# Token numbers that travel with the scattered rows, in the expert layers of a transformer stack on one core

## The edit

A row's token number becomes column 129 of the row and is scattered with it. GpSimd copies the numbers into that column at the start of the stage; for that the row buffer of the odd stages has a stride of 129. The second scatter, VectorE's computation of its places and the load of the owners go away. The loaded rows of a tile carry the owners, so the rows of tiles 0 and 1 are loaded too, the row buffers are a ring of five instead of three, and a row load waits for the result scatter that last used its buffer. Unused slots get spare places from two row buffers in HBM that are filled ahead by two copies, issued in the fourth stage; the store of zeros and the filling of the owners lists at the start of the program go away.

```diff
-        XN, XNr = zip(*[pair(f"xn{i}", [128, NT, 128]) for i in range(2)])
+        XN, XNr = zip(*[pair(f"xn{i}", [128, NT, 128 + i]) for i in range(2)])
...
-            slot, where = take("slot", 16).bitcast(U32), take("where", 16).bitcast(U32)
...
-            gr = [take("g", 256).rearrange("p (h n) -> p h n", h=2) for _ in range(3)]
+            gr = [take("g", 258).rearrange("p (h n) -> p h n", h=2) for _ in range(RING)]
...
-            Gd, Yd = ins["sorted_x"], ins["token_y"]
-            ids = ins["owners0" if n == 9 else "owners1"]
+            Gd, Yd = ins["sorted0" if n == 9 else "sorted1"], ins["token_y"]
...
-                            a = transpose(e, p[:, h * 128:(h + 1) * 128], gr[i % 3][:, h, :])
+                            a = transpose(e, p[:, h * 128:(h + 1) * 128], gr[i % RING][:, h, 0:128])
...
-                def places():
-                    chain(e.tensor_scalar(half, slf, 2.0 ** -7, None, ALU.mult))
-                    chain(e.tensor_tensor(cmp30, half.unsqueeze(2).to_broadcast([128, NT, 30]),
-                                          iota[:, 1:31].unsqueeze(1).to_broadcast([128, NT, 30]), ALU.is_ge))
-                    e.tensor_reduce(half, cmp30, X, ALU.add)
-                    chain(e.tensor_scalar(s30, slf, 30.0, None, ALU.mult))
-                    e.scalar_tensor_tensor(where, half, -3839.0, s30, ALU.mult, ALU.add).then_inc(*slot_set.tick(n, "place"))
...
                     elif s == "up":
                         up(i)
-                        if i == 0:
-                            places()
...
             def pool(q):
                 e = q.e
-                q.wait_ge(*zero_in.at())
+                e.tensor_copy(xn[:, :, 128].bitcast(U32), tokens[:, :]).then_inc(*steppool.tick())
+                q.wait_ge(*steppool.now())
+                q.wait_ge(*unsorted_in.at())
                 q.wait_ge(*slot_set.at(n))
                 for t in range(NT):
                     e.indirect_dma_start(Gd, bass.IndirectOffsetOnAxis(ap=slot[:, t:t + 1], axis=0), xn[:, t, :],
                                          None).then_inc(*sorted_in.land(n))
-                q.wait_ge(*slot_set.at(n, "place"))
-                for t in range(NT):
-                    e.indirect_dma_start(ids, bass.IndirectOffsetOnAxis(ap=where[:, t:t + 1], axis=0), tokens[:, t:t + 1],
-                                         None).then_inc(*ids_in.land(n))
-                q.wait_ge(*owner_in.at(n, "owner"))
                 for i in range(NTL):
+                    q.wait_ge(*(ids_in.at(n) if i < EARLY else g_load[i % 3].at(n, i)))
                     q.wait_ge(*l3_y.at(n, i, 0))
                     for h in range(2):
-                        e.indirect_dma_start(Yd, bass.IndirectOffsetOnAxis(ap=owner[:, 2 * i + h:2 * i + h + 1], axis=0),
+                        e.indirect_dma_start(Yd, bass.IndirectOffsetOnAxis(ap=gr[i % RING][:, h, 128:129].bitcast(U32), axis=0),
                                              yr[i % RING][:, h, :], None).then_inc(*y_land[i % RING].land(n, i))
...
                 def load_g(i):
                     if i >= EARLY + 3:
                         q.wait_ge(*dispatched.at(n, i - 3))
+                    if i >= RING:
+                        q.wait_ge(*y_land[i % RING].at(n, i - RING))
                     q.wait_ge(*sorted_in.at(n))
-                    e.dma_start(gr[i % 3], G2[i]).then_inc(*g_load[i % 3].land(n, i))
+                    e.dma_start(gr[i % RING], G2[i]).then_inc(*(ids_in.land(n) if i < EARLY else g_load[i % 3].land(n, i)))
...
                 load_g(EARLY + 1)
+                for i in range(EARLY):
+                    load_g(i)
                 for i in range(NTL):
...
-                    if i == 1:
-                        q.wait_ge(*ids_in.at(n))
-                        e.dma_start(owner, ids.rearrange("(p j) o -> p (j o)", p=128)).then_inc(*owner_in.land(n, "owner"))
...
         def pool_program(q):
-            q.e.memset(zeros, 0.0).then_inc(*zero_set.tick())
...
-            q.wait_ge(*zero_set.at())
-            e.dma_start(ins["sorted_x"].rearrange("(i p) n -> p i n", p=128), zeros.rearrange("p (i n) -> p i n", n=128)).then_inc(*zero_in.land())
             first_pre.sp(q)
-            e.dma_start(tokens[:, :], ins["token_ids"]).then_inc(*zero_in.land())
-            for o in ("owners0", "owners1"):
-                e.dma_start(*(z.rearrange("(p j) o -> p (j o)", p=128) for z in (ins[o], ins["spare_rows"]))).then_inc(*zero_in.land())
-            q.wait_ge(*zero_in.at())
             barrier(q, 0)
             for n, (s, nxt) in enumerate(stages):
                 s.sp(q)
+                if n == 3:
+                    e.dma_start(tokens[:, :], ins["token_ids"]).then_inc(*unsorted_in.land())
+                    for o in ("sorted0", "sorted1"):
+                        e.dma_start(*(z.rearrange("(p i) n -> p (i n)", p=128) for z in (ins[o], ins["unsorted"]))).then_inc(*unsorted_in.land())
```

More of the change, by code:

```diff
@@ L239, in norm_dve @@
                 for t in range(4 * c, 4 * c + 4):
-                    a = q.e.tensor_scalar(XN[m % 2][:, t, :], x[:, t, :], mv[:, t, 0:1], rs[:, t:t + 1], ALU.subtract, ALU.mult)
+                    a = q.e.tensor_scalar(XN[m % 2][:, t, 0:128], x[:, t, :], mv[:, t, 0:1], rs[:, t:t + 1], ALU.subtract, ALU.mult)
                 a.then_inc(*xn_vector.tick(m, c))
@@ L246, in norm_act @@
                 for t in range(4 * c, 4 * c + 4):
-                    a = q.e.activation(XN[m % 2][:, t, :], x[:, t, :], ACT.Identity, bias=nb[:, t:t + 1], scale=rs[:, t:t + 1])
+                    a = q.e.activation(XN[m % 2][:, t, 0:128], x[:, t, :], ACT.Identity, bias=nb[:, t:t + 1], scale=rs[:, t:t + 1])
                 a.then_inc(*xn_scalar.tick(m, c))
@@ L255, in features_pe @@
             for j in range(4):
-                a = transpose(q.e, p[:, j * 128:(j + 1) * 128], XN[m % 2][:, 4 * c + j, :])
+                a = transpose(q.e, p[:, j * 128:(j + 1) * 128], XN[m % 2][:, 4 * c + j, 0:128])
             a.then_inc(*feat.tick(m, c))
@@ L392, in sp @@
                 q.e.dma_start(rw, ins["L0_ffn_router_w"]).then_inc(*pre_in[m % 2].land(m))
-            xn = XN[m % 2][:, :, :].rearrange("p t n -> p (t n)")
+            xn = XN[m % 2][:, :, 0:128].rearrange("p t n -> p (t n)")
             hi, lo = XNr[1 - m % 2], XTr[1 - m % 2]
@@ L1748, in build @@
         l3_gelu2, l3_y = (signal(n) for n in ("l3_gelu2", "l3_y"))
-        zero_in, sorted_in = signal("zero_in"), signal("sorted_in")
+        unsorted_in, sorted_in = signal("unsorted_in"), signal("sorted_in")
         ex_load = in_load + out_load
@@ L1753, in build @@
         y_land = [signal(f"y_land{i}") for i in range(5)]
-        y_back, owner_in = x_in, x_in[0]
+        y_back = x_in
         tokens = sb("tokens", [128, NT], U32)
@@ L1758, in pre_l3 @@
             wr, wrb = take("wr", 8), take("wrb", 8)
-            xn = XN[m % 2][:, :, :].rearrange("p t n -> p (t n)")
             hi, lo = XNr[1 - m % 2], XTr[1 - m % 2]
-            cut = lambda z, c: z[:, c * 512:(c + 1) * 512]
+            cut = lambda z, c: z[:, c * 512:(c + 1) * 512].rearrange("p (t n) -> p t n", t=4)
+            xn = lambda c: XN[m % 2][:, 4 * c:4 * c + 4, 0:128]
             def sp(q):
@@ L1768, in halve_act @@
                 q.wait_ge(*xn_set(m).at(m, c))
-                q.e.copy(cut(hi, c), cut(xn, c)).then_inc(*x_hi.tick(m, "in", c))
+                q.e.copy(cut(hi, c), xn(c)).then_inc(*x_hi.tick(m, "in", c))
             def halve_pool(q, c):
                 q.wait_ge(*x_hi.at(m, "in", c))
-                q.e.tensor_tensor(cut(lo, c), cut(xn, c), cut(hi, c).bitcast(F32), ALU.subtract).then_inc(*x_lo.tick(m, "in", c))
+                q.e.tensor_tensor(cut(lo, c), xn(c), cut(hi, c).bitcast(F32), ALU.subtract).then_inc(*x_lo.tick(m, "in", c))
             return Pre(sp, (wrb, (hi, lo)), route=wr, halve_act=halve_act, halve_pool=halve_pool)
@@ L1788, in l3_ffn @@
             n8, cum, n8b = take("n8", 8), take("cum", 8), take("n8b", 8)
-            slot, where = take("slot", 16).bitcast(U32), take("where", 16).bitcast(U32)
-            half, s30, gelu_table = take("half", 16), take("s30", 16), take("gelu", 1)
-            cmp30 = take("cmp30", 16 * 30).rearrange("p (t k) -> p t k", k=30)
-            owner = take("owner", 2 * NTL).bitcast(U32)
-            gr = [take("g", 256).rearrange("p (h n) -> p h n", h=2) for _ in range(3)]
+            slot, gelu_table = take("slot", 16).bitcast(U32), take("gelu", 1)
+            gr = [take("g", 258).rearrange("p (h n) -> p h n", h=2) for _ in range(RING)]
             xr = [fine("xx", 256) for _ in range(2)]
@@ L2768, in build @@
         cb0 = take("cb0", CONST_B.shape[1])
-        zeros = take("zeros", 3840)
-        zero_set = signal("zero_set")
         nxt = first_pre = prepare(0)
@@ L2948 @@
     arrays["token_ids"] = np.arange(2048, dtype=np.uint32).reshape(16, 128).T.copy()
-    arrays["spare_rows"] = np.arange(2048, 2048 + 3840, dtype=np.uint32)[:, None]
```

(8 more changed lines are left out.)

## The program it belongs to

```
def _L3_ffn_ref(hidden_states, Wr, br, W1, b1, W2, b2, W3, b3):
    x = hidden_states.reshape(-1, d)
    router_logits = x @ Wr + br
    expert_mask = one_hot(argmax(router_logits, axis=-1), num_experts)
    out = zeros_like(x)
    for e in range(num_experts):
        h = gelu(x @ W1[e] + b1[e])
        h = gelu(h @ W2[e] + b2[e])
        y = h @ W3[e] + b3[e]
        out = out + expert_mask[:, e:e + 1] * y
    return out
...
x = x + 0.5 * _L3_ffn_ref(_layernorm(x), ...)
x = x + _L3_attn_ref(_layernorm(x), ...)
x = x + 0.5 * _L3_ffn_ref(_layernorm(x), ...)
```

## Baseline

| | before |
|---|---|
| median of 3 runs (lowest to highest) | 1897.41 us (1896.42 to 1897.43) |
| the profiled execution, its own time | 1902.18 us |
| its span | 1900.4 us |
| granted TensorE clock, mean | 0.887 |
| TensorE busy | 1566.6 us (82%) |
| VectorE busy | 1239.4 us (65%) |
| ScalarE busy | 1028.3 us (54%) |
| GpSimd busy | 646.2 us (34%) |

### Profiler output for the unedited kernel

The page is one execution under the profiler, slowest core; times in us unless marked ns, Lnnn a source line. Parts: engine busy times, 40 slices in busy tenths (PEclk is TensorE's granted clock), DMA queues, the critical chain, the costliest instruction groups (busy, mean ns, idle before and its releaser), DMA issues.

```text
span 1900.4 us, 25690 instructions
## 1 busy us (share of the span) xinstructions
PE 1566.6 (82%) x9076; PEld 1078.6 (57%) x9076; DVE 1239.4 (65%) x2903; ACT 1028.3 (54%) x1862; POOL 646.2 (34%) x675
## 2 busy tenths in 40 slices
PE   4998399998799699859989877985695799995596
PEld 3776133333477588538869756974594222224586
DVE  5687388884688743564346865774484688865476
ACT  2554278787454355345447624752374378882264
POOL 3674200001377200223055657664434100002632
PEclk9998579999799799969989987987697699996798
DMA  4110714400221200010000010003272722300355
GB/s 149 59 55 12 141 28 51 51 1 1 75 68 38 67 1 1 1 45 1 1 11 1 1 45 1 1 1 103 65 217 60 171 45 41 51 1 23 115 170 151
DMA packets 109590, 100.71 MB, mean 53 GB/s; under 512 B 18566, under 2 KB 95350, under 8 KB 109240
## 3 DMA queue, kind: packets, MB, share of 16 engines
q1 hardware_dynamic: 104702, 92.23, 20.7%
q0 software_dynamic: 3968, 6.05, 0.9%
q10 hardware_dynamic: 792, 0.79, 0.2%
HBM read 85.26 MB, written 13.81 MB: 52 GB/s over the span
## 4 chain that ended last, share of the span: by engine, by line
PE 29%; DVE 15%; ACT 3%; issue 3%; another core or an unknown queue 3%; DMA 2%; POOL 2%; SPq 1%; POOLq 1%; DVEq 0%; ACTq 0%
PE bank L93 6%; PE bank L94 6%; PE bank L95 6%; DVE x L1511 5%; PE bank L2349 2%; PE bank L2394 2%; PE bank L2379 2%; DVE mx L2566 2%; DVE hl L1999 1%; DVE st L201 1%; POOL rs L219 1%; PE bank L184 1%; PE bank L1868 1%; DVE xn L240 1%
## 5 line engine op out<-in xcount | busy, mean ns | idle before, releaser
L2566 DVE TENSOR_REDUCE mx<-bank 128x1 f32<-128x512 f32 (+1 forms) x512 | 317.8, 679 | 69.4 <-PE bank L2349 69.3
L2496 ACT ACTIVATE e<-bank 128x512 f32<-128x512 f32 x512 | 266.9, 603 | 59.0 <-PE bank L2379 58.3
L2379 PE MATMUL bank<-qq,kk 99*128 99x512 bf16 (+1 forms) x512 | 163.1, 394 | 5.3 <-ACT e L2496 5.3
L2633 POOL TENSOR_TENSOR osb<-ot,rc 128x128 f32<-128x128 f32 x32 | 13.9, 435 | 441.1 <-DVE rc L2591 441.1
L1527 POOL TENSOR_TENSOR midl<-mid,midh 128x512 fp32r<-128x512 f32 (+1 forms) x96 | 131.8, 1381 | 72.8 <-ACT midh L1447 72.6
L2379 PEld LDWEIGHTS bank<-qq,kk 99*128 99x128 bf16 (+1 forms) x512 | 39.7, 98 | 160.9 <-ACT e L2496 134.5
L1043 DVE TENSOR_TENSOR hl<-q,hh 128x512 fp32r<-128x512 f32 x64 | 44.8, 699 | 127.8 <-ACT hh L1013 105.8
L93 PE MATMUL bank<-wdh,midh 128*128 128x256 f32 (+1 forms) x384 | 112.9, 294 | 9.9 <-DVE x L1511 9.7
L2349 PE MATMUL bank<-qq,kk 72*128 72x512 bf16 x256 | 91.6, 420 | 30.8 <-DMA qq<-scratch 22.3
L2480 ACT CAST qq<-bank 3x512 bf16<-3x512 f32 (+1 forms) x128 | 73.9, 577 | 67.8 <-PE bank L2356 63.9
L218 POOL TENSOR_SCALAR rs<-mv 128x4 f32<-128x4 f32 x48 | 11.5, 239 | 290.8 <-DVE mv L205 289.6
(11 more groups left out here) (406 smaller groups left out, 4615.4 us busy)
## 6 DMA issues: line engine op xcount, KB each, us to landing
w<-in_L_ffn_W SPq DMA_DIRECT2D x30, 512.0 KB
w<-in_L_ffn_W SPq DMA_DIRECT2D x30, 256.0 KB
qq<-scratch SPq DMA_DIRECT2D x19, 384.0 KB
w<-in_L_ffn_w_kernel SPq DMA_DIRECT2D x16, 344.0 KB
w<-in_L_ffn_w_kernel SPq DMA_DIRECT2D x16, 320.0 KB
wo<-in_L_ffn_wo_kernel SPq DMA_DIRECT2D x16, 320.0 KB
w<-in_L_ffn_W SPq DMA_DIRECT2D x30, 128.0 KB
g<-sorted_x SPq DMA_DIRECT2D x26, 128.0 KB
```

The lines of the kernel that those rows point to most:

```text
L2379: e.matmul(b_bank(t, u, j), keys(kk[0:K], t, b)[:, k * 128:(k + 1) * 128], queries(qq[0:K], t, b), start=True, stop=True).then_inc(*at_b.t ...
L2496: e.activation(er[u][:, j * 512:(j + 1) * 512], b_bank(t, u, j), ACT.Exp, bias=0.0, scale=scale).then_inc(*at_e.tick(n, t, u, j))
L2566: e.tensor_reduce(mxa[t % 3][:, o:o + nkb], bank[place_a["a", t, u, j]].rearrange("p (k n) -> p k n", k=nkb), X, ALU.max).then_inc(*at_max ...
```

## Timing with the edit

Faster: a run takes 1.6% less time than it did.

| | before | after |
|---|---|---|
| median of 6 runs (lowest to highest) | 1897.42 us (1896.42 to 1903.99) | 1869.42 us (1863.57 to 1876.83) |
| ratio to before, 95% interval | | 0.9836 (0.9818 to 0.9855) |
| span of the profiled execution | 1900.4 us | 1875.0 us |
| granted TensorE clock, mean | 0.887 | 0.894 |
| GpSimd busy | 646.2 us | 606.9 us |

What follows compares the result with a forecast made beforehand. The prediction took the expert stages to be bound by the tile flow through TensorE, ScalarE and VectorE, halted by GpSimd's scatters. It summed 1897.4 - 29.5 - 3 + 5 to about 1868 us, 8 in 10 between 1856 and 1883.

Steps and rivals of the forecast that it cites:

- What bounds the kernel there: Two expert stages: tiles passing through TensorE, ScalarE and VectorE stand still while GpSimd scatters; dropping the second scatter gains 29.5 us.
- The allowance of 3 us: Expert stages: a little more gained from dropping VectorE's places and from a TensorE that doesn't cool down; 3 us in the sum.
- The rival that it named: Expert stages: stalls come from next tiles' weight loads and stay, longer rows and copies cost 5 us: 1902 us; slower 0.04.
- The store at the start was hidden: Program start: the 1.92 MB store that the copies replace took 11.0 us but was hidden, so removing it gains nothing.
- The allowance of 5 us for the two copies: Fourth stage, DMA nearly idle: two copies of 1.98 MB may disturb by up to 5 us.
- What may move to the first scatter: Expert stages: some loss may move to the first scatter instead; no size given.
- Rows of 516 bytes: First scatter of each expert stage: rows of 516 instead of 512 bytes, listed as added, without a size of their own.
- The rest of the owners' chain: Expert stages: the read-back of the owners and GpSimd's wait for it are dropped; no gain counted for them.

## Afterwards

### Why the prediction was right, and where a term was off

The main cause of the measured outcome is the second scatter itself: while GpSimd sends 16 indirect DMAs in a row, ScalarE, TensorE, VectorE and SyncE's DMA issues stand still or go on slowly for much of the time, and the change drops one such run from each expert stage. It is shown from both sides. With 16 scatters that nobody reads added to the kernel after, at the place of the old ones, the kernel took 1906.1 us where before took 1903.9 us on that chip (ratio 1.0019, 0.9997 to 1.0042), with stalls of 18.6 us in the first expert stage. With one scatter instead of 16 in the kernel before, and all that hung on it left in place, it took 0.9867 of before, where the change took 0.9836; the two expert stages became 12.0 and 10.7 us shorter, with the change 13.6 and 17.3 us.

- **What bounds the kernel there.** The prediction read two waits that no engine explains, 3.51 and 10.87 us in the first expert stage, and 2.06 and 13.03 us of ScalarE in the second, as the scatter's doing, since they began inside it and the last of each stage ended 1 to 2 us behind it. That was right, and their sum of 29.5 us, with an allowance of 3 us for VectorE's places and the clock, stands against expert stages that became 13.6 and 17.3 us shorter, 30.9 together. That the flow stands still while GpSimd sends was put too strongly: under the row scatter of the kernel after, from 1316.84 us on, TensorE's matmuls followed one another without a gap up to 1326.4 us.
- **The allowance of 3 us** was worked out from no row. The places alone stood in the chain for 1.75 us in each expert stage of the kernel before with one scatter instead of 16. What the clock gave back no run separates; its mean rose from 0.887 to 0.894.
- **The rival that it named**, that the stalls came from weight loads of the next tiles, is out. With one row scatter instead of 16 in the kernel after the weights were loaded as before, and ScalarE's 15.8 us of waits without a releaser under the row scatter of the first expert stage were gone; the kernel took 0.9666 of before.
- **The store at the start was hidden.** Right: VectorE's first routing operation of the first layer came at 30.5 us, before at 30.3 us.
- **The allowance of 5 us for the two copies** in the fourth stage was wrong: no loss shows. They landed 11.6 us after their issue, beside work that needs no DMA: from the first statistics that lead into that stage to the next ones 62.6 us passed, before 64.2 us. Six profiled kernels with the copies reached the first expert stage at 1292.9 to 1308.7 us, the two without them at 1302.3 and 1303.4 us.
- **What may move to the first scatter** was named and not put into the sum, and nothing moved. The stalls under the row scatter are longer in the first expert stage, 4.68 + 11.08 = 15.8 us against 11.5 us in one piece, but they end 31.2 us after the stage's start, before 31.1 us; ahead of them ScalarE stood 1.4 us longer for the weights in the kernel before, and for 2.28 us with no wait that the profile shows. The kernel before with one scatter of token numbers instead of 16, which is the same up to there, had 5.12 + 11.15 us. In the second stage they end 30.9 us after its start in both. Rows of 516 bytes didn't lengthen the scatter: 20.6 us before, 20.1 us after, in the second stage.
- **The sum.** Its terms, 1897.4 - 29.5 - 3 + 5, add up to 1869.9 us, where the forecast says 1868. That both lie within 2 us of 1869.42 us is partly luck: without the 5 us that weren't lost the terms give 1864.9 us. The stages (30.9 us) and the ratio (31 us) come closer to the forecast gain of 29.5 + 3 = 32.5 us than the difference of the medians, 28.0 us, does.
- **The rest of the owners' chain**, the list's way through HBM and GpSimd's wait for it, stood in the sum at nothing. With one scatter instead of 16 and the chain left in, the first expert stage took 134.2 us, 1.6 us more than after the change, about what the places take, but the second 143.1 us, 6.6 us more, of which the places can make 1.75; whether there the chain lies on the path, or that run was slower for another reason, isn't told apart.

What keeps the engines from going on under a run of scatters stays open. Full DMA engines can't be the whole of it: in the stall of 10.87 us in the first expert stage of the kernel before, they were full for some 3 us and then at most half busy for 7 us (busy tenths from 1351 to 1362 us in 40 slices), and the scatter's own queue, the software one, took 1.9% of their time (packets, MB, share of 16 engines):

```profile
DMA  9957999973400000001225454000000000000293
...
q1 hardware_dynamic: 1465, 1.04, 34.2%
q0 software_dynamic: 286, 0.01, 1.9%
```

Under the row scatter of the second expert stage of the kernel after TensorE's matmuls without a wait of their own started 1.4 to 2.1 us apart, where 0.2 us was the distance 3 us behind its end. SyncE's DMA issues under the second scatter of the kernel before, in the same stage, started 1.41, 1.42, 2.11 and 2.10 us apart. So the long distances on both engines are near multiples of 0.7 us, while the scatters were sent every 1.26 us; why is not shown. Sixteen plain writes of the same pieces from GpSimd's queue brought no such wait in the first expert stage and 3.7 us in the second, but they were over in 8.77 us; a run of scatters takes 20 us.

### What to carry to other kernels

A run of indirect DMAs from GpSimd is not free for the other engines, however idle GpSimd is; here one of 16 was worth 12.0 us in the first expert stage when it was taken out and 18.6 us when it was put back. Look in the chain of waits for pieces without a releaser that start inside such a run and end 1 to 3 us behind it, and let data that go the same way (a row and its number) share one scatter. Don't judge such a scatter by its landing time or its bytes; add it once more with nobody reading it, and the difference is its price. Spreading it is no cure by itself: in this kernel, whose expert stages live on their loads, 16 scatters of 4-byte pieces cost more between the loads than in one run.

### What the runs showed that was not expected

Sixteen scatters of 4-byte pieces cost 18.6 us in the first expert stage when they came in one run early in the stage, and 40.3 us (172.9 - 132.6) when they were spread, one behind each tile's results and two behind one of them, as the weights then came late: ScalarE waited 36.9 us for them in 100 us. GpSimd takes 0.96 us for a scatter of 128 pieces, every 1.26 us, and 0.55 us (8.77 / 16) for a plain write of 128 pieces. The page "DMA: Bandwidth & Descriptors" of the Trainium skill, under SWDGE vs HWDGE vs iDMA, has a core of GpSimd compute the descriptors of its DMAs in software; that GpSimd is busy for 0.96 us with each scatter agrees with it.
